# Features of batch b+2 begun at the end of batch b and finished half-way through b+1, with banks and routing reordered

**Profile.** How to read it: one execution, slowest core, us unless ns; L and a number is a source line. 1 busy time by engine, 2 the same in 40 slices (tenths; PEclk the granted TensorE clock), 3 DMA queues, 4 the chain that set the end, 5 groups by cost and what they waited for, 6 DMA issues and landing times. The chain is left out here.

```text
span 1068.7 us, 25322 instructions
## 1 busy us (share of the span) xinstructions
PE 779.1 (73%) x7726; PEld 485.8 (45%) x7727; DVE 759.6 (71%) x1965; ACT 590.9 (55%) x915; POOL 646.3 (60%) x948
## 2 busy tenths in 40 slices
PE   3579898798788788888877973997888888882000
PEld 2334444344344444444444433876667666661000
DVE  2657777877787797788779546998767777773542
ACT  1268866676675676667567731654455555552233
POOL 5146666866776686677678563830366666665543
PEclk9679998898898899889889875999999999996555
DMA  6000101111110110111011013333233333333444
GB/s 172 11 1 11 31 21 41 41 29 33 40 42 17 43 43 27 35 40 39 20 40 36 31 47 98 118 111 108 63 86 85 89 86 81 82 84 103 127 129 126
DMA packets 99943, 65.93 MB, mean 62 GB/s; under 512 B 9340, under 2 KB 93702, under 8 KB 99888
## 3 DMA queue, kind: packets, MB, share of 16 engines
q1 hardware_dynamic: 82672, 43.97, 15.1%
q0 software_dynamic: 8768, 17.07, 4.9%
q10 hardware_dynamic: 8448, 4.20, 1.4%
HBM read 34.50 MB, written 31.74 MB: 62 GB/s over the span
## 5 line engine op out<-in xcount | busy, mean ns | idle before, releaser
L662 ACT ACTIVATE probs<-S 128x1024 f32<-128x1024 f32 x320 | 322.8, 1033 | 166.7 <-PE S L442 119.6
L347 POOL TENSOR_SCALAR_AFFINE_SELECT probs<-probs 128x256 f32<-128x256 f32 (+1 forms) x448 | 220.6, 517 | 174.8 <-ACT probs L662 173.9
L1228 POOL DMA_INDIRECT z_scratch<-y,rows x144 | 145.2, 1009 | 126.9 <-ACT y L1363 93.8
L457 PE MATMUL O<-probs,v_aug 128*32 128x512 f32 (+3 forms) x2048 | 184.2, 481 | 5.3 <-POOL probs L347 5.3
L232 POOL DMA_INDIRECT rows_scratch<-xrow,slot_i x128 | 132.5, 1035 | 37.2 <-issue 31.4
L442 PE MATMUL S<-qkT 32*128 32x512 f16 (+3 forms) x1024 | 142.7, 321 | 12.8 <-ACT probs L662 6.9
L1371 ACT ACTIVATE th<-S 128x512 f32<-128x512 f32 x104 | 62.1, 597 | 140.9 <-PE S L1266 137.7
L1445 DVE SCALAR_TENSOR_TENSOR gated<-th,S 128x512 f32<-128x512 f32 x104 | 71.3, 686 | 61.7 <-ACT th L1371 60.3
L1266 PE MATMUL S<-xT_rt,w_T 128*128 128x256 f16 x864 | 107.8, 275 | 8.9 <-issue 5.1
L1288 PE MATMUL O<-w_T,hid 128*128 (+1 forms) x1248 | 92.7, 220 | 11.3 <-DVE hid L1462 5.7
L422 PE MATMUL W<-ident,feat 128*128 128x128 f16 x512 | 55.2, 274 | 59.3 <-DVE rt_logit L883 46.1
(11 more groups left out here) (154 smaller groups left out, 1293.5 us busy)
## 6 DMA issues: line engine op xcount, KB each, us to landing
rows<-rows_scratch SPq DMA_DIRECT2D x72, 130.0 KB, 2.2
z<-z_scratch SPq DMA_DIRECT2D x32, 256.0 KB, 3.9
x_in<-in_L_attn_x ACTq DMA_DIRECT2D x16, 256.0 KB, 2.9
x_scratch<-x SPq DMA_DIRECT2D x16, 256.0 KB, 2.3
x1T_scratch<-x1T SPq DMA_DIRECT2D x16, 256.0 KB, 2.3
xT_sh<-x1T_scratch SPq DMA_DIRECT2D x32, 128.0 KB, 2.6
x_in<-x_scratch SPq DMA_DIRECT2D x32, 128.0 KB, 2.3
out<-res SPq DMA_DIRECT2D x16, 256.0 KB, 2.4
```

Of the source, the lines that this page charges most:

```text
L347: pool.affine_select(out=v, in_=v, compare_op=ALU.is_ge, fill=0.0, base=0, pattern=[[0, v.shape[1]], [1, P]], channel_multiplier=-1).then_ ...
L457: mm = pe.matmul(O[g % 2][32 * j:32 * j + 32, kb * P:T], v_aug[:, par, kb, 4 * g + j, :], probs[:, g % 2, c, col:col + T - kb * P], start= ...
L662: act.activation(probs[:, g % 2, c, :], S[(g + c) % 2][:, :], ACT.Exp, scale=-SCALE / SPLIT_UP ** 2).then_inc(s_exp, 1)
L1228: pool.indirect_dma_start(out=z_dram, in_=y[:, r, a, :], in_offset=None, out_offset=bass.IndirectOffsetOnAxis(ap=rows[:, r, a, P + 1:P + 2 ...
```

**Old kernel.**

| what | before |
|---|---|
| median of 3 runs (lowest to highest) | 1068.68 us (1059.69 to 1068.98) |
| the profiled execution: time, span | 1070.54 us, 1068.7 us |
| busy in the span: PE, DVE, ACT, POOL | 779.1, 759.6, 590.9, 646.3 us |
| stretch 334.7 to 372.4 us (37.7 us): PE, DVE, ACT, POOL busy | 31.38, 29.90, 25.09, 26.96 us |
| the same stretch: granted TensorE clock | 0.91 |
| start of POOL's pow (L339) in two batches that follow each other | 333.97 and 371.61 us |
| stretch 603 to 1068 us: granted TensorE clock | 0.85 |

**Task.**

```python
def plucker_lines(p1, p2):                    # 6 products of pairs, scaled to length 1
    parts = [p1[..., i] * p2[..., j] - p1[..., j] * p2[..., i] for i, j in PAIRS]
    lines = stack(parts, -1)
    return lines / maximum(norm(lines, axis=-1), 1e-12)

# x: (16, 512, 128); 16 heads of 8
bg = concatenate([x, x_prev], -1)             # x_prev: x one token earlier
q = plucker_lines(heads(bg @ W1_q.T), heads(bg @ W2_q.T))
k = plucker_lines(heads(x @ W1_k.T), heads(x @ W2_k.T))
attn = softmax(where(causal, einsum('bhtc,bhsc->bhts', q, k @ J6.T) * 6 ** -0.5, -inf))
o = einsum('bhts,bhsd->bhtd', attn, heads(x @ Wv.T + bv))
x1 = layernorm(x + merge(o) @ Wo.T + bo)
probs = sigmoid(x1 @ Wr.T + rb)               # 8 experts, the best 2 of each token
out = expert(x1, shared) + sum(cw[..., e] * expert(x1, e) for e in range(8))
return layernorm(x1 + out)
```

**Patch.** Points of b+2 are projected, copied and multiplied at the end of batch b (those of batch 1 still in batch 0), so the transpose of x, its copy and the line terms move with them. On VectorE the choice of experts moves from the start of the batch after its logits to the end of the batch of its logits, the norm and split of b-2 go ahead of the line work, and the four divisions by the softmax sums follow the inverse norms. On TensorE the ranks come earlier, the last two output transposes, the router and the output projection shift by a chunk or so, and each feature transpose is one slot earlier. The waits that hand the two `W` banks on follow the new order. Each part of the diff is in the order of the file.

```diff
@@ -352,8 +352,8 @@
                 if routes(b):
                     inv_std(b - 2)
                 mask(b, 0, (0, 1))
-                if not last:
-                    line_products(b + 1)
+                if first:
+                    line_products(1)
                 mask(b, 0, (2, 3, 4))
                 mask(b, 1, (0, 1, 2))
                 for g, t in ((1, 0), (2, 1), (3, 3)):
@@ -364,7 +364,10 @@
                         if sends(b):
                             dispatch(pool, b - 3, 1 - par, (2,))
                         mask(b, 2, (3, 4))
-                mask(b, 3, (3, 4))
+                mask(b, 3, (3,))
+                if ahead(b):
+                    line_products(b + 2)
+                mask(b, 3, (4,))
             over_batches(pool, body)
             inv_std(NB - 2)
...
                 if g == 0:
                     pe.wait_ge(feat_done, c + 1)
-                elif g >= 2 or isinstance(c, int) and c == 0:
+                    if not (isinstance(c, int) and c < 3):
+                        pe.wait_ge(logit_read, c - 2)
+                elif g == 1:
+                    if not (isinstance(c, int) and c < 2):
+                        pe.wait_ge(y_read, c - 1)
+                else:
                     pe.wait_ge(featT_read, HP * c + g - 1)
                 for s in range(2):
...
 
                 if t == 0:
                     pe.wait_ge(o_read, HP * (c + 1))
-
-                    pe.wait_ge(pts_read, 2 * (c + 3) if after else 2 * NB)
                     if not (isinstance(c, int) and c < 2):
                         pe.wait_ge(rank_read, c)
                 elif t == 1:
                     if after:
                         pe.wait_ge(val_read, c + 3)
                     else:
-                        pe.wait_ge(featT_read, HP * NB)
                         pe.wait_ge(y_read, c)
...
                 mm.then_inc(y_full, 1)
@@ -510,10 +519,10 @@
             def transpose_x1(c, par):
 
                 pe.wait_ge(split_done, c + 1)
-
-                pe.wait_ge(rank_read, c + 1)
                 if not (isinstance(c, int) and c == NB - 1):
                     pe.wait_ge(outT_read, NT * (c + 1) + 3)
+                else:
+                    pe.wait_ge(rank_read, c + 1)
                 halves = xrow[:, par, :, 0, 0:P].bitcast(FP16)
                 w = W1[:, :].bitcast(FP16).rearrange("p (s n) -> p s n", s=2)
...
@@ -553,11 +562,13 @@
                     scores(b, par, g, (c,))
 
                 logits(0, 0)
-                if not last:
-                    project_points(b + 1, 0)
+                if first:
+                    project_points(1, 0)
                 logits(0, 1)
-                if not last:
-                    project_points(b + 1, 1)
+                if first:
+                    project_points(1, 1)
+                if sends(b):
+                    ranks(b - 3)
                 logits(0, 2)
                 if not first:
...
@@ -565,8 +576,6 @@
                 if not first:
                     weigh(b - 1, 1 - par, 3, (1, 2, 3))
                 logits(0, 4)
-                if sends(b):
-                    ranks(b - 3)
                 if not last:
                     project_values(b + 1)
                 logits(1, 0)
@@ -574,11 +583,11 @@
                     transpose_out(b - 1, 0, not last)
                     transpose_out(b - 1, 1, not last)
                 logits(1, 1)
+                logits(1, 2)
+                weigh(b, par, 0, (0,))
                 if not first:
                     transpose_out(b - 1, 2, not last)
                     transpose_out(b - 1, 3, not last)
-                logits(1, 2)
-                weigh(b, par, 0, (0,))
                 logits(1, 3)
                 weigh(b, par, 0, (1, 2, 3))
                 logits(1, 4)
@@ -587,40 +596,43 @@
                 logits(2, 0)
                 if routes(b):
                     transpose_x1(b - 2, par)
+                if ahead(b):
+                    if first:
+                        pe.wait_ge(val_read, 2)
+                    else:
+                        pe.wait_ge(oT_read, b)
+                    transpose_x(b + 2, par)
                 logits(2, 1)
+                logits(2, 2)
+                weigh(b, par, 1, (0,))
+                if routes(b):
+                    router(b - 2, par)
+                logits(2, 3)
+                weigh(b, par, 1, (1, 2, 3))
                 if not first:
                     project_out(b - 1)
-                logits(2, 2)
-                weigh(b, par, 1, (0,))
-                logits(2, 3)
-                weigh(b, par, 1, (1, 2, 3))
                 logits(2, 4)
-                if routes(b):
-                    router(b - 2, par)
+                if not last:
+                    transpose_feat(b + 1, 0)
                 logits(3, 0)
                 if not last:
                     if first:
-                        pe.wait_ge(val_read, 2)
-                    if routes(b):
-                        pe.wait_ge(logit_read, b - 1)
-                    transpose_feat(b + 1, 0)
+                        pe.wait_ge(xT_read, 3)
+                    transpose_feat(b + 1, 1)
                 logits(3, 1)
                 if not last:
-                    if not first:
-                        pe.wait_ge(y_read, b)
-                    transpose_feat(b + 1, 1)
+                    transpose_feat(b + 1, 2)
                 logits(3, 2)
                 weigh(b, par, 2, (0,))
                 if not last:
-                    transpose_feat(b + 1, 2)
+                    transpose_feat(b + 1, 3)
                 logits(3, 3)
                 weigh(b, par, 2, (1, 2, 3))
-                if not last:
-                    transpose_feat(b + 1, 3)
+                if ahead(b):
+                    project_points(b + 2, 0)
                 logits(3, 4)
                 if ahead(b):
-                    pe.wait_ge(featT_read, HP * (b + 2))
-                    transpose_x(b + 2, par)
+                    project_points(b + 2, 1)
...
@@ -694,37 +706,42 @@
             copy_values(0, 0)
 
             def body(b, par, first, last):
-                if ahead(b):
-                    load_x(b + 2, par)
                 exps(b, 0, (0,))
-                if not last:
-                    copy_points(b + 1, 0)
+                if first:
+                    copy_points(1, 0)
                 exps(b, 0, (1,))
-                if not last:
-                    copy_points(b + 1, 1)
+                if first:
+                    copy_points(1, 1)
                 exps(b, 0, (2, 3))
                 if not first:
                     copy_out(b - 1, 3)
                 exps(b, 0, (4,))
                 if not last:
                     copy_values(b + 1, 1 - par)
+                if ahead(b):
+                    load_x(b + 2, par)
                 exps(b, 1, (0, 1, 2, 3))
                 copy_out(b, 0)
                 exps(b, 1, (4,))
+                exps(b, 2, (0,))
                 if not first:
                     copy_oT(b - 1)
-                exps(b, 2, (0,))
+                exps(b, 2, (1,))
                 if routes(b):
                     copy_x1T(b - 2, par)
-                exps(b, 2, (1, 2, 3))
+                exps(b, 2, (2, 3))
                 copy_out(b, 1)
                 exps(b, 2, (4,))
-                exps(b, 3, (0, 1))
+                exps(b, 3, (0,))
                 if routes(b):
                     tanh_logits(b - 2)
-                exps(b, 3, (2, 3))
+                exps(b, 3, (1, 2, 3))
                 copy_out(b, 2)
+                if ahead(b):
+                    copy_points(b + 2, 0)
                 exps(b, 3, (4,))
+                if ahead(b):
+                    copy_points(b + 2, 1)
             over_batches(act, body)
             copy_out(NB - 1, 3)
...
@@ -943,31 +960,25 @@
 
             def body(b, par, first, last):
                 count[0] = 0
-                if sends(b):
-                    choose(b - 3, 1 - par)
-                if not last:
-                    line_terms(b + 1)
+                if first:
+                    line_terms(1)
                 if sends(b):
                     slots(b - 3, 1 - par)
-
-                if not last:
-                    subtract_terms(b + 1)
-                if not first:
-                    normalise(b - 1, 0)
-                    normalise(b - 1, 1)
-                if not last:
-                    square_lines()
-                if not first:
-                    normalise(b - 1, 2)
-                    normalise(b - 1, 3)
-                if not last:
-                    sum_squares()
                 if routes(b):
                     norm_out(b - 2, par)
                     split(b - 2, par)
                 if not last:
+                    subtract_terms(b + 1)
+                    square_lines()
+                    sum_squares()
                     inverse_norms()
+                if not first:
+                    for t in range(NT):
```

(20 more changed lines are left out.)

**After the run.** Slower: a run takes 7.0% more time than it did.

| what | before | after |
|---|---|---|
| median (lowest to highest) | 1068.75 us (1059.69 to 1073.84) | 1141.94 us (1138.66 to 1146.09) |
| ratio, 95% interval | 1 | 1.0702 [1.0669, 1.0735] |
| profiled execution: time, span | 1070.54, 1068.7 us | 1135.64, 1133.7 us |
| pow of batch 2 to pow of batch 14, 12 batches | 450.42 us (37.5 each) | 512.91 us (42.7 each) |
| first expert matmul | 661.35 us | 728.94 us |

The kernel became 7.0% slower. In the profiled executions the first expert matmul comes 67.6 us later and the experts' stage is 2.6 us shorter, which makes the 65.0 us between the spans. Of the 67.6 us, 62.5 lie in the 12 steady batches; batch 2 is reached 9.7 us later, and the last batches take 4.6 us less.

A forecast was written before the change was run, and what follows sets the result against it. A ring of waits bounds the attention batch: about 17.5 us to the division, 20.6 TensorE, 0.6 copy, 1.3 wait, 40.0 in all. That is 2.4 more per batch, 34 to 45 us over about 14: 1,106 us, range 1,065 to 1,140.

The forecast's parts named there:

- The ring: Waits through GpSimd, VectorE and TensorE, one batch long: forecast 40.0 us, 2.4 more than now.
- The part from the copied points to the division: GpSimd's products 3.39 us, mask 0.5, pow 1.48; VectorE's norm, split, inverse norms 8.6, subtract to sum included; division 0.6: about 17.5.
- The step that failed: TensorE from division to end of points: 30.3 us before, less 2.0 for pieces outside, 5.2 stalls, about 2.5 slow matmuls: 20.6.
- the stall before the features: TensorE stands 3.27 us before the first feature transpose; projecting the points of b+2 at the end of b removes it.
- The extra per batch: Attention batch 2.4 us longer than now; over about 14 batches, with some slowing of matmuls, 34 to 45 us.
- The wait for the last mask: New stall at GpSimd's last mask, now behind the products; with that at the division it may slow matmuls again.
- The way to the other side: Norms and divisions shrink without GpSimd beside them, TensorE no longer stalls: batch 35 us, about 1,030 us; faster by over 1%: 0.17.

**Why the prediction had the direction right and the size wrong.**

**Main cause.** The change put the four divisions by the softmax sums behind the inverse norms in VectorE's list, while TensorE still needs the first of them early in the batch, for its third output transpose. With the divisions alone put ahead of the inverse norms the changed kernel took 1077.46 us, ratio 1.0065 to the kernel before, in place of 1.0702: nine tenths of the loss. With the divisions alone put behind them, the kernel before took 1158.79 us, ratio 1.0889. So this one move is enough for the loss, and without it little of the loss is left. The prediction named this cause, so the direction was not luck.

**The ring, forecast at 40.0 us a batch.** A ring is a chain of waits that comes back to its start one batch later. The forecast one was right: copied points, GpSimd's products, the mask, the pow, VectorE's norm, line work, inverse norms and division, then TensorE up to the next points. It measured 42.7 us as the mean of 12 batches and 42.2 in the batch read here. The part from the copied points to the division was said to be 17.5 us and took 16.8 (points copied at 371.65, division done at 388.46); in it the last mask took 0.63 us where 0.5 was put.

**The step that failed** is the other part, TensorE from the division to the copied points, put at 20.6 us of work, 1.3 of waits and 0.6 for the copy, 22.5 in all. It took 25.4 (346.24 to 371.65). Waits came to 2.9 us (1.05 for the attention output, 1.02 for the normalised rows, 0.79 for a copied feature), 1.6 more than the 1.3, since only the first was foreseen. Slow matmuls behind the division came to 1.5 where none were counted: eight transposes 1.97 us and not 1.09, four score pieces 0.61 and not 0.39, the weighing 1.93 and not 1.50. The prediction had taken 2.5 us of slow matmuls off this stretch together with the stall before the features, and named their return only as an extra of up to 11 us over all batches (34 to 45). Here the stall that moved took its slow matmuls with it. The extra per batch was 5.2 us rather than 2.4, that of the kernel 73.2 rather than 34 to 45, and the time fell just outside the range, 1141.94 against 1140 us.

**The wait for the last mask** (2.80 us a batch) was named as a new stall beside the division. It is there, but TensorE's wait was not on the ring, though the mask's own 0.63 us on GpSimd are: with the mask put ahead of the products the kernel took 1139.06 us, ratio 1.0667 against 1.0702, intervals that overlap, and TensorE's wait for the division grew from 2.5 to 7.1 us.

**The stall before the features** (3.27 us) did go, as forecast, but by itself that bought nothing: the kernel before with only its divisions moved loses it as well and is the slowest of all.

**The way to the other side**, VectorE running ahead at 35 us a batch, did not come about. Part of its condition did: the inverse norms took 4.5 us in place of 5.5 (341.01 to 345.53 against 351.11 to 356.62) and the pow 1.08 in place of 1.48, but the norm grew from 1.30 to 1.61; whether GpSimd's work beside them is the reason was not tried. Nor did the 35 us come about when TensorE's waits were taken away one by one. With the divisions directly behind norm and split and the mask ahead of the products, TensorE stood 3.07 us for the copy of the transposed x, which VectorE had behind the features (1077.65 us, ratio 1.0120). With that copy moved ahead too, it stood 0.89 us for the features and the router's logits that VectorE reads directly behind them (1073.60 us, ratio 1.0070), and a batch took 37.4 us, as good as the 37.5 of the kernel before. What is left of the loss there does not show in the steady batches; batch 2 is reached 7.5 us later, and why was not tried.

**Why the waits only moved on.** VectorE works its list in order, and the line work at its head cannot begin before the new points; what stands behind it is late, whatever it is. The Trainium skill, PSUM — Partial Sum Buffer, Engine vs sequencer instructions, calls VectorE's queue strictly first in, first out; the trace agrees, since the divisions, whose input TensorE had transposed by 341.97, start only behind the last inverse norm (345.16, then 345.66).

**What to carry to other kernels.**

When work is begun a batch earlier, write down for each engine's list what now stands in front of the small results that another engine asks for early; here a division of 0.6 us stood behind 7.7 us of line work and inverse norms (337.84 to 345.53), and its price was the wait, not the 0.6. Price a batch as the longest ring through all engines, and add to every stall that a ring keeps the slow matmuls that it showed where it stood before. Removing a wait that is long but off the ring gains nothing: the sign is that another wait grows by as much as was removed.

**What the runs showed of the hardware.**

After a wait of 2.47 us TensorE ran at the lower of its two levels: eight transposes took 1.97 us behind it, at a granted clock of 0.50, and the eight of the same shape before it 1.09, at 1.00. The Trainium skill, TensorE: Matmul & The Clock Gate, What's actually happening, says that the array is gated between 1.2 and 2.4 GHz by how busy it has been; the two granted clocks, 0.50 and 1.00 of full speed, agree with the two levels. The length of a wait alone did not tell: a wait of 1.17 us for the copied attention output was followed by four x transposes in 0.66 us (granted clock 1.00) with the divisions directly behind the split, and in 1.11 us (0.51) when the copy of x was moved ahead as well. What decides between the two these runs do not show.

GpSimd's pow on 128x4 elements took 1.48 us in most batches of the kernel before and 1.01 to 1.08 in the changed one; what ran beside it was different, and the cause was not tried.
